# Larger blocks for the DRAM round trip of K and Q, one reduce for the squares, V copied by ScalarE, and a later output projection

## The edit

K and Q go to DRAM by tile in blocks: a tile's columns of all four groups of heads lie side by side, in DRAM and in the operands, with two stores each for K and Q and four loads each. In the first batch's tiles 4 to 7 the keys' stores and loads come first, and a store may be issued before an earlier one's load; the queries follow. The heads' order in the weights changes to match. The sums of squares of the first batch are taken in one reduce at the start of attention. V of tiles 0 to 6 is copied by ScalarE, and VectorE's rotation waits for it. The exponential has no bias; V and its ones are scaled by 2^-40 instead. Beside the second batch the output projection of a tile stands in phases 8 to 14 of the stretch one earlier, in place of phases 0 to 6.

```diff
-PART = G * 16
-STORES = 5 * 16
+STORES = 16 * 2
+LOADS = 16 * G
...
-        parts_dram = nc.dram_tensor("parts_dram", [B, 2 * ROWS * H, L], F32, kind="Internal").ap()
+        parts_dram = nc.dram_tensor("parts_dram", [B, NT, 2 * ROWS * G, NG * P], F32, kind="Internal").ap()
...
-        Kop = sb("Kop", [P, B, NG, L], F32R)
-        Qop = sb("Qop", [P, B, NG, L], F32R)
+        Kop = sb("Kop", [P, B, NT, NG, P], F32R)
+        Qop = sb("Qop", [P, B, NT, NG, P], F32R)
...
             v.wait_ge(qkv_ready, f + 1)
+            if f >= NS:
+                v.wait_ge(squares_ready, f - NS + 1)
+            if f < NT - 1:
+                v.wait_ge(v_copied, f + 1)
...
-            v.tensor_copy(V[:, (b * NT + t) * D:(b * NT + t + 1) * D], bank[:, 2 * D:3 * D]).then_inc(v_copied, 1)
+            if f >= NT - 1:
+                v.tensor_copy(V[:, f * D:(f + 1) * D], bank[:, 2 * D:3 * D]).then_inc(v_copied, 1)
...
+        def head_norms(v):
+
+            v.wait_ge(squares_ready, NT)
+            v.tensor_reduce(norms[:, 0:NT, :].rearrange("p t (q h) -> p (t q) h", q=2),
+                            squares[:, :, :].rearrange("p t (q d h) -> p (t q) h d", q=2, d=DH), AX.X,
+                            ALU.add).then_inc(norms_ready, NT)
+
         def d_squares(g, f, s):
             g.wait_ge(qk_ready, f + 1)
-            g.tensor_tensor(qk_sin[:, s, :], qk_cos[:, s, :], qk_cos[:, s, :], ALU.mult).then_inc(squares_ready, 1)
+            to = squares[:, f, :] if f < NT else qk_sin[:, s, :]
+            g.tensor_tensor(to, qk_cos[:, s, :], qk_cos[:, s, :], ALU.mult).then_inc(squares_ready, 1)
+
+        def v_copy(a, f, bank):
+            a.wait_ge(qkv_ready, f + 1)
+            a.copy(V[:, f * D:(f + 1) * D], bank[:, 2 * D:3 * D]).then_inc(v_copied, 1)
...
-                a.wait_ge(parts_stored[r], STORES * (f // RING))
+                for qk in range(2):
+                    stored(a, f - RING, qk)
...
-        def d_store(sp, b, t):
-
-
-
-            i, cols = b * NT + t, slice(t * P, (t + 1) * P)
-            r = i % RING
-            dst = parts_dram[b, :, cols].rearrange("(q s p) n -> p q s n", q=2, s=4)
+        def d_store(sp, b, t, qk):
+
+
+
+            i, r = b * NT + t, (b * NT + t) % RING
+            rows = parts_dram[b, t].rearrange("(q x e) (k n) -> q x (e k) n", q=2, x=4, k=NG)[qk]
             sp.wait_ge(low_ready, i + 1)
-            sp.dma_start(dst[:, 0, 0:2], partsT[:, r, 0]).then_inc(parts_stored[r], 16)
-            sp.dma_start(dst[:, 1, 0:2], partsT[:, r, 1]).then_inc(parts_stored[r], 16)
-            sp.dma_start(dst[:, 0, 2:4], partsT[:, r, 0]).then_inc(parts_stored[r], 16)
-            for k in range(2):
-                sp.dma_start(dst[:, 1, 3 - k], partsT[:, r, 1, k]).then_inc(parts_stored[r], 16)
-            sp.wait_ge(parts_stored[r], STORES * (i // RING + 1))
-
-        def load(sp, operand, qk, b, cols, sem):
-
-            view = parts_dram[b, qk * ROWS * H:(qk + 1) * ROWS * H, cols].rearrange("(r k m) n -> m r k n", k=NG, m=G)
+            for j in range(2):
+                slots = slice(2 * j, 2 * j + 2) if qk else slice(j, 4, 2)
+                sp.dma_start(rows[slots].rearrange("x p n -> p x n"), partsT[:, r, qk]).then_inc(parts_stored[qk][r], 16)
+
+        def stored(e, i, qk):
+            e.wait_ge(parts_stored[qk][i % RING], STORES * (i // RING + 1))
+
+        def load(sp, operand, qk, b, first, last, sem):
+
+            view = parts_dram[b, first:last].rearrange("t (q r m) c -> q m r t c", q=2, m=G)
             for m in range(G):
-                sp.dma_start(operand[32 * m:32 * m + ROWS, b, :, cols].bitcast(F32), view[m]).then_inc(sem, 16)
+                dst = operand[32 * m:32 * m + ROWS, b, first:last].rearrange("r t k n -> r t (k n)")
+                sp.dma_start(dst.bitcast(F32), view[qk, m]).then_inc(sem, 16)
...
-            i = p - (MIXED - 1)
+            i = p - (MIXED - 2)
...
-                cols = slice(t * P, (t + 1) * P)
-                d_store(sp, b, t)
-                load(sp, Kop, 1, b, cols, first_loaded[b] if t < QT else keys_loaded[b][t - QT])
-                if t < QT or b:
-                    load(sp, Qop, 0, b, cols, first_loaded[b] if t < QT else second_loaded[b])
+                d_store(sp, b, t, 1)
+                d_store(sp, b, t, 0)
+                stored(sp, b * NT + t, 1)
+                load(sp, Kop, 1, b, t, t + 1, first_loaded[b] if t < QT else keys_loaded[b][t - QT])
+                stored(sp, b * NT + t, 0)
+                load(sp, Qop, 0, b, t, t + 1, first_loaded[b] if t < QT else second_loaded[b])
...
+            def keys(t):
+                stored(sp, t, 1)
+                load(sp, Kop, 1, 0, t, t + 1, keys_loaded[0][t - QT])
+
+            for t in range(QT):
                 one_tile(0, t)
-            load(sp, Qop, 0, 0, slice(QC, L), second_loaded[0])
+            d_store(sp, 0, QT, 1)
+            keys(QT)
+            d_store(sp, 0, QT + 1, 1)
+            d_store(sp, 0, QT + 2, 1)
+            keys(QT + 1)
+            d_store(sp, 0, QT + 3, 1)
+            keys(QT + 2)
+            keys(QT + 3)
+            for t in range(QT, NT):
+                d_store(sp, 0, t, 0)
+            for t in range(QT, NT):
+                stored(sp, t, 0)
+            load(sp, Qop, 0, 0, QT, NT, second_loaded[0])
...
+            d_low(g, NT - 3)
             d_squares(g, NT - 1, 1)
-            for t in range(NT - 3, NT):
+            for t in range(NT - 2, NT):
...
-                for p in at_phase(e, 6):
+                for p in at_phase(e, 14):
...
-                    None if first else lambda: d_norms(v, t - 1, t - 1, 1 - k)))
+                    None if last else lambda: a_normalise(v, t + 4, t + 3, 1 - k), None))
...
+                d_high(v, NT - 3)
                 d_rope(v, 0, NT - 1, NT - 1, 1, ps[3][:, 1, :])
-                d_high(v, NT - 3)
-                d_norms(v, NT - 1, NT - 1, 1)
...
+                    head_norms(v)
                     largest_norm(0)
...
+                for p in at_phase(e, 13):
+                    for i in late_outputs(p):
+                        output(i, b1[:, P:2 * P])
                 for p in at_phase(e, 5):
                     residual(p - 1 - F2, b1)
-                    for i in late_outputs(p):
-                        output(i, b1[:, P:2 * P])
...
+                if missing < 2:
+                    v_copy(a, t - 1, ps[2 + (1 - k)][:, 1, :])
...
-                ones = one[:, 0:1].unsqueeze(2).unsqueeze(3).to_broadcast([P, NT, G, DH])
-                g.tensor_tensor(Vop[u % 2][:, :, :, 0:DH], src, ones, ALU.mult).then_inc(vop_ready, 1)
+                src = V[:, b * NT * D:(b + 1) * NT * D].rearrange("p (t m k d) -> p t m k d", t=NT, m=G, k=NG)[:, :, :, k]
+                scale = bound[:, 0:1].unsqueeze(2).unsqueeze(3).to_broadcast([P, NT, G, DH])
+                g.tensor_tensor(Vop[u % 2][:, :, :, 0:DH], src, scale, ALU.mult).then_inc(vop_ready, 1)
...
-                             bias=minus_bound[:, 0:1], scale=SM_SCALE).then_inc(probs_ready, 1)
+                             scale=SM_SCALE).then_inc(probs_ready, 1)
...
-                for p in at_phase(e, 1):
+                for p in at_phase(e, 9):
...
-                    last = pe.matmul(ps[pr][:, q, :], Kop[r0:r0 + ROWS, b, k, st * P:(st + 1) * P],
-                                     Qop[r0:r0 + ROWS, b, k, half * QC:(half + 1) * QC], start=True, stop=True)
+                    last = pe.matmul(ps[pr][:, q, :], Kop[r0:r0 + ROWS, b, st, k, :],
+                                     Qop[r0:r0 + ROWS, b, half * QT:(half + 1) * QT, k, :], start=True, stop=True)
...
-                for i in late_outputs(p):
-                    pe.wait_ge(moments_ready, F2 + i + 1)
...
-                    for i in late_outputs(p):
-                        w_transpose(pe, i, b1)
...
-                    for i in late_outputs(p):
-                        w_project(pe, i, i % 2, b1[:, P:2 * P])
...
+                    for i in late_outputs(c):
+                        pe.wait_ge(moments_ready, F2 + i + 1)
                     b_down(pe, c, c % 2, b1)
                 for p in at_phase(2 * step, 6):
                     up(p)
+                for p in at_phase(2 * step, 8):
+                    for i in late_outputs(p):
+                        pe.wait_ge(gu_used, p + 1)
+                        w_transpose(pe, i, b1)
+                for p in at_phase(2 * step, 10):
+                    for i in late_outputs(p):
+                        w_project(pe, i, i % 2, b1[:, P:2 * P])
```

More of the change, by code:

```diff
@@ L37 @@
 SM_SCALE = 1.0 / float(np.sqrt(DH))
-BOUND = 28.0
-NORM_LIMIT = (BOUND / SM_SCALE) ** 2
+BOUND_BITS = 40
+NORM_LIMIT = (BOUND_BITS * float(np.log(2.0)) / SM_SCALE) ** 2
 PRED = float(np.float32(1.0 - 2.0 ** -24))
@@ L106, in program @@
         eps = sb("eps", [P, 1])
-        one = sb("one", [P, 1])
-        minus_bound = sb("minus_bound", [P, 1])
+        bound = sb("bound", [P, 1])
         wt0 = sb("wt0", [P, FJ * D])
```

(74 more changed lines are left out.)

## The computation

```python
def ffn(x):            # F = 352; q4: blocks of 16 scaled by max|x|/6, rounded to {0,.5,1,1.5,2,3,4,6}
    h = silu(q4(x) @ q4(w_gate).T) * (q4(x) @ q4(w_up).T)
    return q4(h) @ q4(w_down).T
def attn(x):           # rope on q and k
    q, k, v = rope(x @ W_q.T), rope(x @ W_k.T), x @ W_v.T
    return softmax(q k^T / sqrt(8)) v  @ W_o.T
x = x + 0.5 * ffn(layernorm(x))
x = x + attn(layernorm(x))
x = x + 0.5 * ffn(layernorm(x))
```

## The kernel as it stood

| | |
|---|---|
| median of 3 runs | 466.08 us (465.81 to 467.97) |
| profiled execution, its own time | 465.86 us |
| its span | 464.0 us |
| TensorE (matmul) busy | 382.6 us (82%) |
| VectorE busy | 298.5 us (64%) |
| ScalarE busy | 302.1 us (65%) |
| GpSimd busy | 69.9 us (15%) |
| first scores start | 98.46 us |
| VectorE busy from 40 to 66 us | 25.41 us |

### Profiler output for the unedited kernel

One profiled execution on the slowest core, in us unless ns is written; L12 is line 12 of the kernel. 1 busy time (PEld: TensorE's weight loads), 2 busy tenths in 40 slices (PEclk: granted clock), 3 DMA queues, 4 the chain that ended last, 5 costly groups with the idle time before them and its releaser, 6 DMA issues.

```text
span 464.0 us, 6630 instructions
## 1 busy us (share of the span) xinstructions
PE 382.6 (82%) x2191; PEld 156.5 (34%) x2191; DVE 298.5 (64%) x1031; ACT 302.1 (65%) x372; POOL 69.9 (15%) x157
## 2 busy tenths in 40 slices
PE   0368568559699999999999999999999999996753
PEld 0234234323132433323333333333333333332432
DVE  5899999873537466464755655665556655566795
ACT  1121122146579889898898989898998989983120
POOL 5012322331020211202211110010100101000100
PEclk9985875757879999999999999999999999998587
DMA  5000033343620311213121120000000010000000
GB/s 171 0 1 0 2 114 113 108 137 92 161 74 23 92 40 54 61 31 90 35 58 53 42 73 21 1 0 2 1 1 1 0 47 6 1 6 8 6 6 17
DMA packets 37424, 20.28 MB, mean 44 GB/s; under 512 B 3403, under 2 KB 36491, under 8 KB 37387
## 3 DMA queue, kind: packets, MB, share of 16 engines
q1 hardware_dynamic: 36811, 19.43, 14.3%
q10 hardware_dynamic: 576, 0.39, 0.3%
HBM read 10.37 MB, written 9.44 MB: 43 GB/s over the span
## 4 chain that ended last, share of the span: by engine, by line
PE 54%; ACT 15%; DVE 13%; SPq 8%; issue 4%; DMA 4%; POOL 1%; DVEq 0%; ACTq 0%; POOLq 0%
PE ps L1113 19%; ACT prob L935 14%; PE ps L1095 13%; SPq L458 5%; PE ps L344 4%; PE ps L301 4%; PE ps L298 4%; DMA parts_dram<-partsT 3%; PE ps L333 2%; PE ps L379 2%; PE ps L1121 2%; DVE bscale L231 1%; PE ps L471 1%; SPq L447 1%; DMA X<-x 1%
## 5 line engine op out<-in xcount | busy, mean ns | idle before, releaser
L935 ACT ACTIVATE prob<-ps,minus_bound 128x1024 f32<-128x1024 f32 x256 | 269.1, 1115 | 43.6 <-PE ps L1095 42.0
L1113 PE MATMUL ps<-prob,Vop 128*32 128x512 f32 x1024 | 139.9, 619 | 0.8 <-issue 0.8
L1095 PE MATMUL ps<-Qop,Kop 32*128 32x512 f32 x512 | 101.0, 509 | 17.9 <-ACT prob L935 12.0
L1095 PEld LDWEIGHTS ps<-Qop,Kop 32*128 32x128 f32 x512 | 41.9, 186 | 146.4 <-ACT prob L935 118.6
L350 DVE SCALAR_TENSOR_TENSOR X<-ps,X 128x128 f32<-128x128 f32 x32 | 9.3, 290 | 51.7 <-PE ps L344 51.5
L344 PE MATMUL ps<-wdT,hT 128*128 128x128 f32 (+1 forms) x192 | 33.9, 320 | 6.4 <-ACT hT L215 6.4
L284 POOL TENSOR_TENSOR rstd<-moments,eps 128x1 f32<-128x1 f32 x48 | 9.2, 191 | 190.9 <-DVE moments L479 126.6
L298 PE MATMUL ps<-wguT,xT 128*128 128x352 f32 x64 | 32.2, 590 | 3.9 <-ACT xT L215 3.8
L215 ACT COPY xT<-ps 128x128 f32<-128x128 f32 x21 | 5.6, 267 | 45.0 <-PE ps L371 27.2
L1113 PEld LDWEIGHTS ps<-prob,Vop 128*32 128x32 f32 x1024 | 20.4, 109 | 40.5 <-issue 36.0
L344 PEld LDWEIGHTS ps<-wdT,hT 128*128 128x128 f32 (+1 forms) x192 | 28.1, 220 | 13.0 <-ACT hT L215 10.4
(11 more groups left out here) (93 smaller groups left out, 460.5 us busy)
## 6 DMA issues: line engine op xcount, KB each, us to landing
parts_dram<-partsT SPq DMA_DIRECT2D x48, 128.0 KB, 1.9
Kop<-parts_dram SPq DMA_DIRECT2D x64, 64.0 KB, 2.2
Qop<-parts_dram SPq DMA_DIRECT2D x48, 64.0 KB, 2.3
parts_dram<-partsT SPq DMA_DIRECT2D x32, 64.0 KB, 1.7
X<-x SPq DMA_DIRECT2D x2, 512.0 KB, 6.0
Qop<-parts_dram SPq DMA_DIRECT2D x4, 256.0 KB, 5.0
out<-X SPq DMA_DIRECT2D x1, 512.0 KB, 2.9
out<-X SPq DMA_DIRECT2D x8, 64.0 KB, 1.6
```

The costliest lines, as they stand in the source:

```text
L935: a.activation(prob[:, step % SLOTS, 2 * pr:2 * pr + 2, :], ps[pr][:, :, :], ACT.Exp, bias=minus_bound[:, 0:1], scale=SM_SCALE).then_inc(p ...
L1095: last = pe.matmul(ps[pr][:, q, :], Kop[r0:r0 + ROWS, b, k, st * P:(st + 1) * P], Qop[r0:r0 + ROWS, b, k, half * QC:(half + 1) * QC], star ...
L1113: last = pe.matmul(ps[2][32 * j:32 * j + 32, u % 2, :], Vop[u % 2][:, st, j, :], prob[:, step % SLOTS, j, :], start=(st == 0), stop=(st == ...
```

## Expected

It took VectorE to pace the head, a load of keys to hold the first unit, and TensorE, alternating with the exponentials, to set the second batch: 3.5 + 4 + 2.5 = 10 us off 466, so 456 us, 450 to 461.

## Timing with the edit

Change in run time: -4.1%.

The kernel after takes 446.71 us (median of 4 runs, 446.06 to 448.70) beside 465.94 us for the kernel before on the same chip, a ratio of 0.9586 with a 95% interval of 0.9544 to 0.9629. The profiled execution has a span of 444.4 us, 19.6 us shorter than 464.0 us. The forecast was 456 us, 450 to 461.

What follows compares the result with a forecast made beforehand.

Steps and rivals of the forecast that it cites:

- The exponentials have the same shape without the bias: Exponentials of the attention steps: dropping the bias operand leaves their shape as it was; no gain counted.
- The keys: First unit's last step: keys' stores cut from five to two and issued earlier remove the whole load wait, 4 us.
- the larger packets change nothing that is waited for: DRAM transfers of K and Q: larger packets shorten no wait on the path; no gain counted.
- The head: Up to first scores, at VectorE's pace: 0.55 us for each of seven tiles, about 4 us, less 0.5 us for one large reduce.
- The moved output projection: Beside the second batch: hidden in steps the exponentials set, less its ScalarE copy; 0.3 us for each of nine tiles, 2.5 us.

## Looking back

### Why the prediction was wrong

The forecast was 10 us off, from three terms: 4 us for a wait for the last keys, 3.5 us for less VectorE work in the head, and 2.5 us for a moved output projection. The kernel gained 19.2 us. The main cause is the exponential without its bias operand. Each of the 256 went from 1115 to 1026 ns. With the bias removed alone from the kernel before, the time fell from 465.58 to 455.06 us; with a column of zeros as bias put back into the kernel after, it rose from 446.71 to 458.05 us. That is 10.5 to 11.3 us of the 19.2 us (12.1 us where both are measured against the kernel before by ratio), and the forecast had nothing for it.

Step by step:

- **The step that failed: "The exponentials have the same shape without the bias".** The forecast took the duration from the shape, and counted zero. In these kernels a bias column with one value for each partition adds 89 ns to an exponential of the same shape, and a column of zeros as much as the bound did (1114 and 1115 ns). The Trainium skill states such a cost, in "ScalarE: Activation LUTs", section "What ACT_TABLE_LOAD costs": each [128,1] pointer operand adds about 93 ns. The traces agree, with 89 ns (1115 less 1026). The 256 exponentials save 22.8 us of ScalarE's work by these rows and 10 to 11 us of time, since in a good part of the steps TensorE sets the pace: a unit beside the second batch's first block took 18.75 us from copy to copy in place of 19.47 us, 0.72 us of the 1.42 us that its sixteen exponentials save.
- **The keys: right in kind, too small in size.** The forecast had 4 us for the wait for the last keys. With SyncE's new order alone put into the kernel before, the time fell by 5.3 us (3.4 to 6.3 us), since the wait of 4.15 us was followed by TensorE at half its clock (granted clock 0.50 from 124 to 130 us, with eight value matmuls at 1.94 us in place of 1.06 us). The reason given, the order and fewer stores, was half right, and "the larger packets change nothing that is waited for" missed: the order is enough alone, but with SyncE's old order put back into the kernel after, it took 446.78 us, the same, where four loads from the larger blocks take SyncE 1.73 us in place of 2.49 us. The last keys then came just in time.
- **The head: about right in size, wrong in place.** The forecast had 3.5 us: 4 us ahead of the first scores, less 0.5 us for one large reduce behind them. With the old copies of V and the old reduces of squares put back on VectorE the kernel after took 450.30 us, 3.6 us more (5.2 us by the ratios to the kernel before, 0.9697 and 0.9586). But from the first statistics to the first scores the kernel before takes 93.7 us and four traces with the new head take 91.5 to 93.1 us, so 0.6 to 2.2 us lie there, and not 4. A part lies behind the first scores: from them to the end of the first unit the kernel after takes 23.1 us and the one with the old work 24.7 us. That the sum came out near is in part luck. The reduce of 2048 elements was put at 2.4 us, from an eighth of it at 0.56 us (eight times that is 4.5 us), and took 3.63 us. It starts at 99.55 us, behind the first scores at 96.82 us, and its cost lies within the 3.6 us.
- **The moved output projection: wrong.** The forecast had 2.5 us, 0.3 us for each of nine tiles, since the projection was thought hidden in a step that ScalarE sets. With the projections put back where they were, the kernel took 446.32 us, no more. They are on the chain of waits with 0.42 us in either place: in such a step too the chain goes from an exponential to the scores, through whatever stands behind them in TensorE's program, to the value matmuls. The transposes did mostly leave the chain, but six matmuls of the down projection take 0.86 us on it in place of 0.67 us. Another place for the projection was not tried.

The parts, 10.5, 5.3 and 3.6 us, add to 19.4 us, beside 19.2 us measured. So close a fit is luck: each is uncertain by a microsecond or more, and with the larger figures, 12.1 and 5.2 us, the sum would be 22.6 us. In the forecast two kinds of error stand against each other, 2.5 us too much for the projection and some 12 us too little for the exponentials and the keys.

### What to carry to other kernels

Where one instruction is repeated hundreds of times on a path, price every operand that the change takes from it or gives it, not its shape alone: 89 ns on each of 256 exponentials was the largest term here. A wait of TensorE can cost more than its length: here one of 4.15 us was followed by matmuls at half the granted clock, and taking it away gave 5.3 us. Work that is moved into a step that another engine sets is not hidden if it stands between that engine's result and what is released by it: follow the chain through the step first.

### What the runs showed of the hardware beyond what was expected

- A column of zeros as bias costs an exponential of 128x1024 as much as the bound did: 1114 and 1115 ns, and 1025 ns without the operand.
- A reduce over 2048 elements for each partition, in groups of eight elements that do not lie side by side, took 3.63 us where one of 256 elements took 0.56 us: 6.5 times for 8 times the elements.
- Loads of the same 64 KB took SyncE 0.43 us to issue in place of 0.62 us (1.73 and 2.49 us for four) once a row's four blocks of 512 bytes lay side by side. Other groups of such loads in the same traces took longer, as eight in 4.07 us.
- The granted clock in the head differs between executions with the same instructions there: 0.51 from 30 to 40 us in the kernel after with the bias of zeros, 1.00 in the kernel after. From the first statistics to the first scores these two take 92.5 and 91.5 us, and the kernel after with the projections put back takes 93.0 us, at 1.00 too. So a difference of a microsecond in the head is not shown by two traces.
